# A graph layer's VectorE turns in another order: where the one-hot selections for TensorE's gathers stand

### What is the reference?

```python
# N = 3125 nodes of D = 96 features, E = 103125 edges sorted by dst, 17 attributes each, all float32
h = relu(layernorm(x))
w = relu(edge_attr @ W1.T + b1) @ W2.T + b2      # one weight row per edge
msg = w * h[src]
agg = segment_sum(msg, dst, N)
out = x + relu(h @ Ws.T + bs + agg @ Wn.T + bn)
```

### Which lines change?

The selections of a half are dealt to four turns, in two groups per turn. They were 3+3, 3+3, 3+3 and 4+3, and become 3+3, 3+4, 3+4 and 3+2. In turns 1 and 2 the second group moves behind the addition of the scatter's window. The reduction of a finished tile in turns 1 to 3 moves behind the first group, and in turn 3 the second group follows it at once, so that the one-hot and the window's addition come after `pick_done`. The attribute remainder `attr_r` goes to the end of turn 3. In turn 0 `attr_lo` and the one-hot go ahead of `src_offsets`. The register load for the window moves to just behind the message.

```diff
--- before.py
+++ after.py
@@ -42,7 +42,7 @@
 KP = P
 assert AGGW >= N + WIN and KS <= P and 0 < REST <= HALF and TILES - UNITS * UNIT * BLOCK <= HTILES - PMAX
 PICKS = PMAX * TILE
-PICKS_LATE = 3
+PICK_PARTS = [(3, 3), (3, 4), (3, 4), (3, 2)]
 
 
 def peg_before(u, k):
@@ -741,9 +741,8 @@
                 if q == 0 and part == 0:
                     wait_count(dve, peg_done, peg_before(u - 1, k) + PEG[k])
                 cols = slice((PMAX - PEG[k]) * TILE, PICKS)
-                c0, c1 = NC * q // HALF, NC * (q + 1) // HALF
-                mid = c1 - PICKS_LATE
-                for c in range(mid, c1) if part else range(c0, mid):
+                c0 = sum(map(sum, PICK_PARTS[:q])) + (PICK_PARTS[q][0] if part else 0)
+                for c in range(c0, c0 + PICK_PARTS[q][part]):
                     last = v.tensor_scalar(pick[k][:, c, cols], srcx[k][:, cols], float(c), None, ALU.is_equal)
                 if q == HALF - 1 and part:
                     last.then_inc(pick_done, 1)
@@ -796,34 +795,39 @@
                 before = not (known(u) and UNIT * u + s == 0)
                 more = not last and not (known(u) and u == UNITS)
                 eu, ek, eq = (u, k, q - 1) if q else (u, 0, HALF - 1) if k else (u - 1, 1, HALF - 1)
+                evacs = peg_ends(ek, eq) if not (known(eu) and 2 * eu + ek <= 0) and not (last and q) else []
                 if q == 0:
-                    for j in peg_ends(ek, eq) if not known(eu) or 0 < 2 * eu + ek else []:
+                    for j in evacs:
                         evacuate(eu, ek, j)
                 if before:
                     message(pu, ps)
-                if q:
-                    for j in peg_ends(ek, eq) if not (last or known(eu) and 2 * eu + ek == 0) else []:
-                        evacuate(eu, ek, j)
-                if q == 0 and more:
-                    src_offsets(nu, nk)
+                if adds:
+                    at = window(qu, qs)
                 if q == 0 and more:
                     attr_lo(nu, nk)
-                if q == 3 and more:
-                    attr_r(u + 1, k)
-                if before:
-                    one_hot(pu, ps)
+                    if before:
+                        one_hot(pu, ps)
+                    src_offsets(nu, nk)
                 if more:
                     picks(nu, nk, q, 0)
-                if adds:
-                    at = window(qu, qs)
-                if more:
-                    picks(nu, nk, q, 1)
+                if q:
+                    for j in evacs:
+                        evacuate(eu, ek, j)
+                    if q == HALF - 1 and more:
+                        picks(nu, nk, q, 1)
+                if before and not (q == 0 and more):
+                    one_hot(pu, ps)
                 if s == CHUNK_S + 1 and not (known(u) and u == 0):
                     dve.wait_ge(chunk_done, u)
                 if adds:
                     aggregate(qu, qs, at)
                 if s == CHUNK_S and not (known(u) and u == 0):
                     chunk(u - 1)
+                if more:
+                    if q < HALF - 1:
+                        picks(nu, nk, q, 1)
+                    else:
+                        attr_r(u + 1, k)
 
             def chunk(c):
```

### What does the profiler show before the change?

One profiled execution on the slowest core, in us unless ns is written; L12 is line 12 of the kernel. 1 busy time (PEld: TensorE's weight loads), 2 busy tenths in 40 slices (PEclk: granted clock), 3 DMA queues, 4 the chain that ended last, 5 costly groups with the idle time before them and its releaser, 6 DMA issues.

```text
span 865.6 us, 23247 instructions
## 1 busy us (share of the span) xinstructions
PE 786.8 (91%) x7240; PEld 713.2 (82%) x7240; DVE 568.9 (66%) x2283; ACT 228.8 (26%) x355; POOL 643.8 (74%) x675
## 2 busy tenths in 40 slices
PE   0679999999999999999999999999999999999997
PEld 0568888888888888888888888888888888888886
DVE  7566666666666666666666666666666666666664
ACT  3622222222222222222222222222222222222221
POOL 4777777777777777777777777777777777777774
PEclk9999999999999999999999999999999999999998
DMA  7633543533443544443443453453353353354351
GB/s 200 116 77 79 110 91 81 114 86 81 103 97 81 103 97 83 96 103 81 95 107 81 89 110 81 84 116 81 81 118 83 81 113 85 81 112 89 81 109 31
DMA packets 156666, 81.96 MB, mean 95 GB/s; under 512 B 132326, under 2 KB 145232, under 8 KB 156654
## 3 DMA queue, kind: packets, MB, share of 16 engines
q1 hardware_dynamic: 132446, 48.24, 25.3%
q0 software_dynamic: 21088, 32.43, 18.8%
q10 hardware_dynamic: 3120, 1.15, 0.5%
HBM read 52.63 MB, written 2.40 MB: 64 GB/s over the span
## 4 chain that ended last, share of the span: by engine, by line
PE 64%; DVE 11%; POOL 10%; issue 10%; DVEq 3%; DMA 2%; ACT 1%; POOLq 0%; SPq 0%
PE ps_g L567 37%; PE ps_l L540 15%; POOL gathered L349 10%; PE ps_ag L552 7%; DVE pick L747 6%; PE ps_l L529 3%; DVEq L781 2%; DVE gathered L768 1%; DVE nat_r L720 1%; DMA stackT<-stack 1%; PE ps_l L521 1%; DMA x_sb<-x_in 0%; DVE msg L760 0%; DMA gathered<-h_rows,idx 0%; PE ps_l L519 0%
## 5 line engine op out<-in xcount | busy, mean ns | idle before, releaser
L349 POOL DMA_INDIRECT gathered<-h_rows,idx x659 | 635.0, 964 | 205.9 <-issue 200.2
L567 PE MATMUL ps_g<-h_part,pick 125*128 125x288 bf16 x3675 | 674.1, 286 | 39.3 <-DVE pick L747 39.3
L567 PEld LDWEIGHTS ps_g<-h_part,pick 125*128 125x128 bf16 x3675 | 354.6, 115 | 61.5 <-issue 46.9
L540 PE MATMUL ps_l<-w_sb,relu 97*128 97x96 f32 x1616 | 291.3, 264 | 0.0
L540 PEld LDWEIGHTS ps_l<-w_sb,relu 97*128 97x128 f32 x1616 | 267.1, 193 | 20.9
L747 DVE TENSOR_SCALAR pick<-srcx 125x384 bf16<-125x384 f16 x1250 | 264.6, 276 | 11.0 <-issue 10.4
L760 DVE TENSOR_TENSOR msg<-ps_l,gathered 128x384 f32<-128x384 f32 x202 | 112.3, 556 | 213.1 <-PE ps_l L540 206.5
L552 PEld LDWEIGHTS ps_ag<-hot,msg 128*96 128x96 f32 x1616 | 230.5, 165 | 25.2 <-DVE msg L760 2.8
L424 ACT ACTIVATE relu<-ps_l 96x512 f32<-96x512 f32 x202 | 119.7, 593 | 412.0 <-PE ps_l L529 410.7
L552 PE MATMUL ps_ag<-hot,msg 128*96 128x32 f32 x1616 | 225.2, 222 | 3.1 <-DVE aggT L788 2.9
L529 PE MATMUL ps_l<-stackT,w_s 122*96 122x512 bf16 x202 | 78.3, 388 | 5.9 <-DMA stackT<-stack 5.3
(11 more groups left out here) (71 smaller groups left out, 115.4 us busy)
## 6 DMA issues: line engine op xcount, KB each, us to landing
gathered<-h_rows,idx POOLq DMA_INDIRECT x659, 2.5
srcb<-src_rows SPq DMA_DIRECT2D x50, 187.5 KB
nat<-attr_half SPq DMA_DIRECT2D x52, 136.0 KB
out_rows<-fin_sb ACTq DMA_DIRECT2D x24, 46.9 KB
x_sb<-x_in SPq DMA_DIRECT2D x1, 1050.0 KB
idx<-src_half SPq DMA_DIRECT2D x51, 8.0 KB, 1.7
stackT<-stack SPq DMA_TRANSPOSE x51
x_sb<-x_in SPq DMA_DIRECT2D x2, 336.0 KB
```

The costliest lines, as they stand in the source:

```text
L349: pool.indirect_dma_start(g_sb[k][:, j, :], None, h_dram[:, :], bass.IndirectOffsetOnAxis(ap=idx_sb[k][:, j:j + 1], axis=0)).then_inc(gath ...
L540: last = mm(ps_l2[s % 2][:, j * D:(j + 1) * D], r_sb[s % 2][:, j * TILE:(j + 1) * TILE], w2_sb[:, :], start=True, stop=True)
L567: last = mm(ps[:, 0:NPARTS * D], pick[k][:, c, at * TILE:(at + 1) * TILE], h_part[:, c].rearrange("p n f -> p (n f)"), start=(c == 0), sto ...
```

### What were the times without the change?

| what | value |
|---|---|
| median of 3 runs | 876.32 us (875.13 to 878.38) |
| profiled execution, its own time | 867.51 us |
| its span | 865.6 us |
| TensorE matmul (PE) busy | 786.8 us, 91%, 7240 instructions |
| VectorE (DVE) busy | 568.9 us, 66%, 2283 |
| ScalarE (ACT) busy | 228.8 us, 26%, 355 |
| GpSimd (POOL) busy | 643.8 us, 74%, 675 |
| selections, L747 | 264.6 us, 1250 of 276 ns |
| TensorE's gather products, L567 | 674.1 us, 3675 of 286 ns |
| GpSimd's gathers, L349 | 635.0 us, 659 of 964 ns; idle before them 205.9 us |
| granted clock of TensorE | 0.996 |

### What was expected?

The prediction took GpSimd's gathers to bound the kernel: 658 steps, some 820 us, plus the start, then a landing of 2.64 us and an unchanged tail. With TensorE's 39 us becoming other waits, it forecast 875.5 us, range 870 to 880.

### Faster or slower?

The kernel now needs 4.1% more time.

The changed kernel takes 910.62 us (median of 4 runs, 909.80 to 914.14) against 875.73 us (873.01 to 878.38): ratio 1.0406, 95% interval 1.0363 to 1.0449. It is slower by 4.1%, outside the range of the prediction.

What follows compares the result with a forecast made beforehand.

Steps and rivals of the forecast that it cites:

- GpSimd's queue of gathers: On GpSimd: its 657 gathers run without stopping until 855 us, wait for none of VectorE's selections, and so set the end.
- the step from one gather to the next: On GpSimd: one gather starts 1.24 us after the last, taken as unchanged by the new order.
- Nothing ends its idle time but the issue gap: On GpSimd before its 657 gathers: only the issue gap of at most 0.3 us ends its idle time.
- some 820 us: On GpSimd: 658 steps between gathers, which with the start were to give the end of its queue.
- TensorE's wait of 39.3 us for selections: On TensorE, 48 waits, once per half unit: the 39 us should turn into VectorE's and TensorE's waiting for gathers.
- the sum over the last turn: VectorE's last turn: over 0.85 us of work taken from before `pick_done`, against a mean TensorE wait of 0.82 us.
- the prediction's alternative: In timed runs TensorE, not GpSimd, is behind; part of 39 us gained, about 866 us; faster by over 0.5%: chance 0.14.
- nearly all of TensorE's wait goes: On TensorE: nearly all of its 39.3 us of waits for selections should go, as the last turn's selections finish earlier.
- The way to the other side: Strongest way to miss: TensorE behind in timed runs, about 866 us; chance of faster by over 0.5% 0.14.
- a wait of ScalarE's copy: On ScalarE: the later attribute remainder delays its copy by under 2 us, where its consumers are a turn away.

### Why was the prediction wrong?

**The step that failed.** The prediction said that GpSimd's queue of gathers sets the end, that none of it waits for VectorE's selections, and that this queue would therefore end when it did before, for 875.5 us. It took the step from one gather to the next (1.24 us) as a constant. It isn't. A gather's 944 ns grow when VectorE is at certain work, and that term the prediction put at nothing: the changed kernel's gathers took 1028 ns in the mean and not 964, 42.3 us in sum, and the profiled span grew by 42.4 us. "Nothing ends its idle time but the issue gap" was a true reading, but it says only that GpSimd doesn't wait between gathers. Such a delay lies inside the instruction's own busy time and shows in no list of waits. The page before held the hint: a mean of 964 ns over a usual 944, and the timeline before had a gather of 1.09 us beside the attribute remainder. So did the prediction's own sum: 658 steps that come to "some 820 us", from the first gather at 20.7 us on, would start the last one at 841 us, and it started at 855.3 us. Of the missing 14 us, 659 × 19.6 ns = 12.9 us are the gathers' time over 944 ns.

**The main cause of the measured outcome.** The gathers, which set the end, got 42.3 us longer because VectorE's instructions hold them up, and the new order puts these where they do so more often and longer. Matched with the ends of VectorE's instructions, the delays add up to 49.0 us against 8.9 us before. The proof is a run in which the order stayed and only the layout of the selections' source changed. In the changed order, selections that read their source as three rows of 128 instead of one row of 384 (the other read below) took 343 instead of 269 ns, VectorE was busy 92 us more, and the kernel took 864.63 us instead of 910.62, with gathers of 959 ns, and no gather's delay in it ends with a selection (in the changed kernel they were 37.1 us). So it is neither the amount of VectorE's work nor its order as such. It isn't TensorE's wait for selections either: in the changed kernel with the second groups of selections put back ahead of the addition of the scatter's window that wait was 10.1 us and the span 10.7 us longer than before, and with the other read in the kernel before the wait was 52.8 us and the time 0.5% longer.

**Which part of the change.** Moving the second group of selections in turns 0 to 2 behind the addition of the scatter's window: done alone in the kernel before, it made it 3.1% slower (gathers 1006 ns); undone alone in the changed kernel, it left 1.2% of the 4.1% (979 ns). Most of the rest was the late attribute remainder: with both undone the kernel took 0.9923 of the time of before, with gathers of 961 ns. Undoing the remainder alone gained nothing (909.85 us, 1026 ns).

**The sum over the runs.** Against the profiled execution before, the gathers' busy time and the span changed by +42.3 and +42.4 us (the change), +28.2 and +28.2 (in the kernel before, the second groups behind the addition), +10.0 and +10.7 (in the changed kernel, these groups ahead again), +41.1 and +41.8 (the remainder back), -3.3 and -2.6 (the other read), -1.6 and -0.6 (groups and remainder back). One for one: GpSimd's gathers set the end, as the prediction held. The medians of the four kernels that were timed beside the same runs of the kernel before (868.71 us) agree: +26.3 us (groups behind, alone), +10.0 (groups ahead again), +41.1 (remainder back) and -4.1 (other read). The exception is the kernel before with the other read, -1.6 us of gathers and +11.7 us of span: its last gather started 17.5 us before the end, where the others' started 10.3 to 11.2 us before it, and there TensorE set the end.

**What was right.** That TensorE's wait of 39.3 us for selections wouldn't be worth 39 us. With the groups and the remainder back but five selections in the last turn, the wait was 7.1 us, as the sum over the last turn foretold, and the time fell by 0.8% and not by 4.5%. Those 0.8% are 7.5 us, to 866.66 us, which is what the prediction's alternative had (TensorE behind in the timed executions, a part of the 39 us gained, 866 us). No trace of an execution of the kernel before as slow as 874 us was kept, so whether that is the reason stays open.

**What was right only without the delays.** That nearly all of TensorE's wait goes. In the changed kernel it rose to 60.7 us. With the same order but selections that don't hold gathers up it was 31.3 us, so the rise goes with the delays. One way is that a message of VectorE waits for gathered rows: a gather that started at 451.81 ended 0.62 us late at 453.37, and the message came 1.5 us after that, at 454.90, after 2.35 us of idle time; all later selections stand behind the message. That is read from one message, and how much of the rise comes this way wasn't measured. With the groups moved behind the addition in the kernel before, the wait rose to 61.2 us with the old last turn, so the last turn isn't its cause.

**The way to the other side.** The prediction sought it in TensorE being the one behind in the timed runs, with a gain. The outcome lay on the other side, slower, to which it gave 6%. Of what could make it slower it priced the late attribute remainder alone, as a wait of ScalarE's copy (ScalarE's idle time before it rose from 122.5 to 265.8 us; with the other read it was still 231.8 us in a kernel of 864.63 us, so it cost nothing that shows); its real price was in the gathers.

**Not the cause: TensorE's clock.** The granted clock fell from 0.996 to 0.975, and a gather product took 289 ns instead of 286. With the groups and the remainder back the clock was 0.988, lower than before, and the kernel was faster than before.

### What carries over to other kernels?

Where GpSimd issues indirect gathers without a pause, read the mean duration of a gather beside its median: the difference, times the count, shows what its gathers lose to delays, which no list of waits shows (here 84 ns × 659 = 55 us, of which 49.0 us were matched with VectorE's work). Before moving VectorE's work, ask what it will run beside; a group that starts together with a gather can cost it the rest of the group. A form of the instruction that is slower on VectorE but leaves GpSimd its way can be the faster one where gathers are held up (343 against 269 ns each, and 5% off the changed kernel). In the kernel before, where little was held up, it gained nothing (ratio 1.0053). With it the two orders lay 1.0% apart by ratios, and not 4.1%.

### What did the runs show of the hardware?

- A gather was held up at two moments, 0.13 us after its start and 0.12 us before its end. Where selections held it up, it was mostly to the end of a whole unbroken group and not of the one at hand (115 of 130 gathers, 36.1 of 37.1 us): one took 1.56 us instead of 0.94, where four selections of some 0.25 us each, 0.17 us apart, ran from its start on.
- Runs of six or seven selections in the kernel before held up hardly any: a run from 453.98 to 455.18 lay across gathers at 453.64 and 454.89, and both took 0.94 us. There VectorE was the one that lost: the third selection of that run took 0.35 us instead of 0.25 and ended 0.09 us after the first gather's end. In the whole trace of the kernel before, 196 of 1250 selections took over 0.29 us, 32 us more than usual in all, and 189 of them ended 0.06 to 0.10 us after the end of a gather. In the changed kernel it was 183 selections and 25 us, and with the other read, in either order, none was longer than usual by that much. What decides which engine waits wasn't settled; the phase in which the two engines fall into step seems to.
- VectorE operations with two operands in SBUF held gathers up as well: the attribute remainder held one up by 0.29 us, and with the second groups ahead again it ended 12.9 us of the delays. The Trainium skill, in "SBUF — State Buffer", section "SBUF: two separate sides", limits this to GpSimd operations that read SBUF; a gather here takes its row numbers from there, so the trace doesn't contradict it.
- TensorE's granted clock was 0.975 in the changed kernel and 0.996 before: beside single waits of up to 2.9 us (1.2 before) for selections it spent 34 us, in 8 stretches ahead of its last 15 us, at the lower of its two levels, 1.2 GHz. The kernel before spent none there ahead of its last 15 us.
